# Decoder layer with routed experts: half the rope projections, a lane shuffle, quadrant masks, and new engine orders in the last tiles

**Profile.** One profiled execution on the slowest core, in us unless ns is written; L12 is line 12 of the kernel. 1 busy time (PEld: TensorE's weight loads), 2 busy tenths in 40 slices (PEclk: granted clock), 3 DMA queues, 4 the chain that ended last, 5 costly groups with the idle time before them and its releaser, 6 DMA issues. The chain is left out here.

```text
span 225.2 us, 6795 instructions
## 1 busy us (share of the span) xinstructions
PE 196.1 (87%) x2197; PEld 146.9 (65%) x2197; DVE 177.4 (79%) x579; ACT 115.8 (51%) x331; POOL 89.0 (40%) x161
## 2 busy tenths in 40 slices
PE   4978799999999999999999997987459999999920
PEld 1354476586686685685685774754229999999920
DVE  3236777888888888878999997889857999999950
ACT  2133553564654654554555653532046888888810
POOL 1024412522522522432423456655615155555551
PEclk9999999999999999999999999799755999999985
DMA  6632544534634666722212010010122133311000
GB/s 203 234 87 70 138 144 127 176 79 135 177 86 127 189 160 163 170 78 77 54 49 74 17 32 12 27 47 18 47 42 55 38 88 96 80 37 32 32 16 0
DMA packets 22594, 19.79 MB, mean 88 GB/s; under 512 B 6151, under 2 KB 17420, under 8 KB 22560
## 3 DMA queue, kind: packets, MB, share of 16 engines
q1 hardware_dynamic: 21024, 16.85, 27.9%
q0 software_dynamic: 1248, 2.12, 2.9%
q10 hardware_dynamic: 288, 0.39, 0.5%
HBM read 15.70 MB, written 4.10 MB: 88 GB/s over the span
## 5 line engine op out<-in xcount | busy, mean ns | idle before, releaser
L1189 POOL TENSOR_SCALAR ve<-mv 128x1 f32<-128x1 f32 x32 | 6.1, 191 | 70.8 <-DVE mv L853 42.3
L1255 POOL DMA_INDIRECT out<-res,xs x23 | 22.3, 970 | 23.6 <-DVE res L1168 22.1
L835 DVE TENSOR_REDUCE sc_max<-ps_sc 128x16 f32<-128x1024 f32 x16 | 19.5, 1222 | 12.8 <-PE ps_sc L432 12.8
L743 ACT ACTIVATE kbd<-qkt,cst 128x128 f32<-128x128 f32 x64 | 20.4, 390 | 10.6 <-POOL qkt L1237 10.6
L432 PE MATMUL ps_sc<-kbd,qkt 32*64 32x256 f32 x256 | 21.1, 398 | 5.2 <-ACT kbd L743 3.2
L645 PE MATMUL ps_sc<-w_sb,ht_sb 128*128 x184 | 24.8, 278 | 0.2 <-issue 0.2
L645 PEld LDWEIGHTS ps_sc<-w_sb,ht_sb 128*128 128x128 f32 x184 | 22.9, 196 | 0.4 <-issue 0.4
L707 ACT ACTIVATE p_sb<-s_sb,s_nmax 128x512 f32<-128x512 f32 x16 | 11.5, 720 | 22.4 <-DVE s_nmax L818 22.4
L699 ACT ACTIVATE pbt<-ps_bt 128x512 f32<-128x512 f32 x32 | 17.4, 595 | 10.9 <-PE ps_bt L469 10.9
L1248 POOL DMA_INDIRECT pages<-x,place_i x16 | 16.2, 1013 | 13.6 <-DVE place_i L1042 10.0
L512 PE MATMUL ps_s<-kt_sb,xt 128*128 128x512 f32 x32 | 19.3, 689 | 1.7 <-DMA xt<-in_x_t 1.7
(11 more groups left out here) (175 smaller groups left out, 471.7 us busy)
## 6 DMA issues: line engine op xcount, KB each, us to landing
x_and_scale<-in_x_and_scale SPq DMA_DIRECT2D x15, 320.0 KB, 3.4
near_sb<-in_w SPq DMA_DIRECT2D x8, 256.0 KB, 2.5
w_sb<-in_w SPq DMA_DIRECT2D x8, 256.0 KB, 3.9
pages<-blank SPq DMA_DIRECT2D x23, 65.0 KB, 3.7
xs<-pages SPq DMA_DIRECT2D x23, 65.0 KB, 1.9
xt<-in_x_t SPq DMA_DIRECT2D x16, 64.0 KB, 3.1
ct<-in_ctx_t SPq DMA_DIRECT2D x16, 64.0 KB, 1.9
mk<-in_mask SPq DMA_DIRECT2D x16, 32.0 KB, 1.9
```

What stands on the lines that cost most here:

```text
L743: mm = nc.scalar.activation(kbd[p.place][:, :, h, :], qkt[p.place][:, P:2 * P].rearrange("p (n k) -> p n k", n=2), ACT.Copy, scale=cst[:, ...
L835: nc.vector.tensor_reduce(sc_max[:, :], ps_sc[:, :].rearrange("p (h k) -> p h k", k=S), AX.X, ALU.max).then_inc(scmax_ready, 1)
L1255: pool.indirect_dma_start(out, bass.IndirectOffsetOnAxis(xs[done.index][:, D:D + 1].bitcast(U32), 0), res[done.place][:, :], None, bounds_ ...
```

**Starting point.**

| | before |
|---|---|
| measured, median of 3 | 227.4 us |
| the profiled execution's own time | 227.02 us |
| its span in the profile | 225.2 us |
| PE (TensorE) busy | 196.1 us, 87% |
| DVE (VectorE) busy | 177.4 us, 79% |
| ACT (ScalarE) busy | 115.8 us, 51% |
| POOL (GpSimd) busy | 89.0 us, 40% |
| PE busy, 60 to 110 us | 49.10 of 50 us |
| PE busy, 145 to 160 us | 10.26 of 15 us |
| PE busy, 160 to 172 us | 7.94 of 12 us, granted clock 0.52 |

**Reference program.**

```python
# 1: attention to 512 fixed keys, scores scaled per column by values of x
qk = einsum('bsd,btd->bst', x, k) * scale[:, None, :]
x = layernorm(x + softmax(qk) @ v)
# 2: cross attention to ctx: 16 heads of 8 features, rope on q and k, key mask
qh, kh = rope(heads(x @ Wq)), rope(heads(ctx @ Wk))   # rope turns the pairs (even, odd)
score = where(mask == 0, -10000., qh @ kh.T / sqrt(8))
x = layernorm(x + merge(softmax(score) @ heads(ctx @ Wv)) @ Wo + bo)
# 3: each row goes to one of 8 experts (argmax of the router), weighted by its probability
h = relu(x @ W1[e] + b1[e])
x = layernorm(x + gate * (h @ W2[e] + b2[e]))
```

**Change tried.** Rope needs each projected value and its neighbour in the pair. Before, the neighbours came from a second projection with swapped weight columns; now VectorE multiplies one projection by the cosines and by the sines, and a lane shuffle swaps neighbours in the second product. The mask goes in by four 64 x 64 matmuls in the four quadrants of TensorE, from a mask twice as wide. Pool does the second normalisation in the slots that still have a tile in `a`. The second sum, its moments and its root have two buffers each. From the slot of the last first scores (a = 15) on, every engine has an order of its own for each slot. In the full slots the order changes on TensorE at three places: the keys' projection comes before the scores, the transposition of x2 between the two halves of the scores.

```diff
-                    for n in range(2):
-                        keep = mb[q.place][:, :].unsqueeze(1).to_broadcast([P, HEADS // 2, S])
-                        mm = nc.tensor.matmul(ps_sc[:, n * BANK:(n + 1) * BANK], ident_bf[:, :], keep, start=True,
-                                              stop=False)
+                for far in range(2):
+                    for n in range(2):
+                        held = (n ^ far) * S
+                        keep = spread(mb[q.place][held:held + S, far * S:(far + 1) * S], 1, [S, HEADS // 2, S])
+                        mm = nc.tensor.matmul(ps_sc[n * S:(n + 1) * S, far * BANK:(far + 1) * BANK],
+                                              ident_bf[held:held + S, held:held + S], keep, start=True, stop=False,
+                                              tile_position=(held, n * S))
...
-                    for n in range(2):
-                        nc.tensor.matmul(ps_p[:, (2 * n + 1) * P:(2 * n + 2) * P], w_qk[:, 2 * n + 1, :],
-                                         ct[p.place][:, :], start=True, stop=True)
+                nc.tensor.matmul(ps_p[:, P:2 * P], w_qk[:, 1, :], ct[p.place][:, :], start=True, stop=True)
...
+            def full_slot(a, p, q, r, w, c):          # TensorE
...
                 if q:
+                    set_mask(q)
                 if p:
+                    project_keys(p)
                 if q:
+                    near_scores(q)
+                if c:
+                    transpose_x2(c)
+                if q:
+                    far_scores(q)
...
+                elif r:
+                    transpose_scores(r)
+                    rank(1)
+                    attend(r)
                     keep_warm(1, ps_bt[:, 0:BANK])
+                    transpose_x2(c)
+                    project_out(w)
+                    router(c)
+                elif w:
+                    project_out(w)
+                    keep_warm(2, ps_bt[:, 0:BANK])
+                    transpose_x2(c)
+                    router(c)
...
+            for j in range(2):                        # ScalarE, ahead of the experts
+                copy_near(Tile(0, j, RING), act.value_load(expert_of[0:1, j:j + 1], min_val=0, max_val=E - 1))
+            exp_logits(NB - 1)
...
-                nc.vector.tensor_tensor(rope_cs[:, :], ps_p[:, :], cst[:, C_COS:C_COS + 4 * P],
+                nc.vector.tensor_tensor(rope_cs[:, :].rearrange("p (n c) -> p n c", n=2),
+                                        spread(ps_p[:, 0:2 * P], 1, [P, 2, 2 * P]),
+                                        cst[:, C_COS:C_COS + 4 * P].rearrange("p (n c) -> p n c", n=2),
                                         ALU.mult).then_inc(rope_ready, 1)
+
+            def swap_pairs(p):
+                dve.wait_ge(rope_ready, p.done)
+                nc.vector.stream_shuffle(rope_cs[:, 2 * P:4 * P], rope_cs[:, 2 * P:4 * P],
+                                         [lane ^ 1 for lane in range(32)]).then_inc(pairs_swapped, 1)
...
                 if c:                                 # VectorE, full slot
                     add_router_bias(c)
-                if w:
-                    normalise2(w)
+                if p:
+                    swap_pairs(p)
                 first_sum(a)
...
                 elif p:
+                    normalise1(p)
                     sums_inverted(w)
                     attended(w)
-                    normalise1(p)
-                    carry_on(0)
...
                 elif q:
                     sums_inverted(w)
                     attended(w)
+                    carry_on(0)
...
-                    carry_on(1)                       # VectorE, slot r
+                    page_ends(1)
+                    last = Tile((w.index + 1) // 2, (w.index + 1) % 2)
+                    sums_inverted(last)
+                    attended(last)
                     second_sum(w)
                     second_moments(w)
                     add_router_bias(c)
+                    second_sum(last)
+                    second_moments(last)
+                elif w:
+                    carry_on(1)
                     pages_with_room()
+                    normalise2(Tile((w.index - 1) // 2, (w.index - 1) % 2))
+                    full_pages()
+                    add_router_bias(c)
                     normalise2(w)
...
                     if w:                             # Pool, full slot
                         root2(w)
                     if p:
                         rope_sum(p)
+                    if w:
+                        normalise2(w)
...
+                elif p:
+                    mask_as_number(p)
+                    add_out_bias(p)
+                    scatter(1)
+                    scatter(2)
+                    rope_sum(p)
+                    root2(w)
+                    for t in range(3, 6):
+                        scatter(t)
+                elif q:
+                    for t in range(6, BATCHES[0][1]):
+                        scatter(t)
+                    root2(w)
+                elif r:
+                    for t in range(BATCHES[1][0], BATCHES[1][0] + 3):
+                        scatter(t)
+                    root2(w)
+                elif w:
+                    root2(w)
+                    for t in range(BATCHES[1][0] + 3, BATCHES[1][1]):
+                        scatter(t)
```

More of the change, by code:

```diff
@@ L141, in decoder_kernel @@
         ct = [sb(f"ct{n}", [P, P]) for n in range(2)]
-        mk = [sb(f"mk{n}", [P, S], I32) for n in range(2)]
+        mk = [sb(f"mk{n}", [P, 2 * S], I32) for n in range(2)]
         x1b = sb("x1b", [P, NT * D])
@@ L149, in decoder_kernel @@
         ident_bf = sb("ident_bf", [P, P], BF16)
-        mb = [sb(f"mb{n}", [P, S], BF16) for n in range(2)]
+        mb = [sb(f"mb{n}", [P, 2 * S], BF16) for n in range(2)]
         sc_max = sb("sc_max", [P, HEADS])
@@ L165, in decoder_kernel @@
         ve1 = sb("ve1", [P, 1])
-        ve2 = sb("ve2", [P, 1])
+        ve2 = [sb(f"ve2_{n}", [P, 1]) for n in range(2)]
         tri_bf = sb("tri_bf", [P, P], BF16)
@@ L513, in keys_scores, with set_mask @@
                                  stop=True).then_inc(s_ready, 1)
[L515 to L522, removed]
+            def set_mask(q):
+                if isinstance(q.index, int) and q.index == 0:
+                    pe.wait_ge(setup_done, SETUP)
+                pe.wait_ge(mb_ready, q.done)
+                wait_before(pe, sd_ready, q)
+                for far in range(2):
[5 more added lines that the diff above has]
+                                              tile_position=(held, n * S))
+                mm.then_inc(mask_set, 1)
@@ new lines, in project_keys, with near_scores @@
+            def project_keys(p):
+                if isinstance(p.index, int) and p.index == 0:
+                    pe.wait_ge(proj_in, PROJ)
+                pe.wait_ge(ctx_in[p.place], (p.group + 1) * 32)
+                wait_before(pe, rope_ready, p)
+                nc.tensor.matmul(ps_p[:, P:2 * P], w_qk[:, 1, :], ct[p.place][:, :], start=True, stop=True)
+            def near_scores(q):
+                pe.wait_ge(kbd_ready, q.index * 2 + 2)
+                pe.wait_ge(mask_set, q.done)
+                score_rows(q, (0, 2)).then_inc(sc_half, 1)
@@ new lines, in far_scores, with transpose_x1, transpose_x2 @@
+            def far_scores(q):
+                pe.wait_ge(sc_half, q.done)
+                score_rows(q, (1, 3)).then_inc(sc_ready, 1)
+            def transpose_x1(p):
+                pe.wait_ge(x1_ready, p.done)
+                nc.tensor.transpose(ps_x1t, x1[p.place][:, :], ident).then_inc(x1t_ready, 1)
+            def transpose_x2(c):
+                pe.wait_ge(x2_ready, c.done)
+                if c.index >= NT - 4:
+                    pe.wait_ge(rope_ready, NT)
+                    wait_before(pe, x2t_copied, c)
+                nc.tensor.transpose(ps_x2t, x2[:, c.index, 0:D], ident).then_inc(x2t_ready, 1)
@@ new lines, in values @@
+            def values(q, c):
+                wait_before(pe, v_copied, q)
+                if c:
+                    wait_before(pe, log_copied, c)
+                if c and c.index == BATCHES[0][1] + 1:
+                    pe.wait_ge(rank_copied, 1)
+                for n in range(2):
+                    for m in range(2):
+                        mm = nc.tensor.matmul(ps_v[m * S:(m + 1) * S, n * (D // 2):(n + 1) * (D // 2)],
+                                              ct[q.place][:, n * S:(n + 1) * S], w_v[:, m, :], start=True,
+                                              stop=True, tile_position=(0, m * S))
+                mm.then_inc(v_ready, 1)
@@ new lines, in project_out, with project_queries, router @@
+            def project_out(w):
+                pe.wait_ge(ao_ready, w.done)
+                nc.tensor.matmul(ps_wo(w), ao[:, :], w_o, start=True, stop=True).then_inc(wo_ready, 1)
+            def project_queries(p, c):
+                pe.wait_ge(x1t_copied, p.done)
+                if c:
```

(205 more changed lines are left out.)

167 lines of the change are left out of this document (64 added, 103 removed).

**Forecast.** The prediction took the ring from scores to spread keys (about 8.1 us), above TensorE's 7.6, to bound the slot. From 227.4 us it subtracted 5 (slots) and 4.5 (tail): 218.0 us, range 212.0 to 222.5.

**After the run.** Faster: a run takes 3.7% less time than it did.

The kernel after takes 218.81 us (median of 4 runs, 218.52 to 220.48) against 227.58 us before on the same chip: a ratio of 0.9626, with a 95% interval of 0.9577 to 0.9675. That is 8.8 us less; 218.0 us had been forecast.

The account below looks back on a forecast made before the run.

Parts of the forecast that it names:

- 5 us for the slots: Full slots: 0.4 us saved a slot over some 13 slots, not the 12 us of TensorE's saving alone.
- 4.5 us for the tail: Tail: last normalisation some 2.5 us earlier, plus perhaps 2 us from the moved carry and earlier weight copies.
- the ring: Full slot: scores, row maximum, DVE, Pool, ACT's key spreading, next scores; goes from 7.9 to about 8.1 us, above TensorE.
- The shuffle: In the ring of a full slot: lengthens it by an estimated 0.35 us, half of the 0.66 us product.
- The 0.4 us from transposing x2 between the halves of the scores: In the ring: some 0.4 us shorter, as an x2 transposition replaces the keys' projection between the score halves.
- TensorE's saving: Full slot on TensorE: less work for projections and mask, from 8.55 us to about 7.6 us a slot.
- From the queries' projection to the router: Full slot on TensorE: the queries' removed projection saves about 0.3 us.
- Around the scores: Full slot on TensorE: the keys' removed projection saves about 0.35 us, as four key records span 0.71 us.
- The third term: Mask on TensorE: four quadrant matmuls for two full ones (0.59 us) save another 0.3 us if quadrants overlap.
- two sum buffers: Tail: both tiles are ready when Pool's scatters end, so the last normalisation comes some 2.5 us earlier.
- the carry: Tail: taken off the path of the next-to-last scores; with the earlier weight copies it brings perhaps 2 us.
- a ring above 8.8 us by contention: Slower case: shuffle and Pool's added work contend, 13 slots lose 0.3 us each, tail wins nothing; 231 us, chance 0.06.

**Why the prediction was right in its sum and wrong in its limits.**

**The main cause.** TensorE sets the length of a full slot, the time from one tile's row maximum (VectorE's maximum over a tile's scores) to the next one's, and the change takes 0.61 us out of its 8.55. With the two removed projections done again as dead work, the slot went from 7.94 to 8.39 us and the kernel from 218.81 to 223.31 us. In the trace of a kernel that differs from after only in one tail step of VectorE (span 216.5 us; no load came late in it), the stretch from the first row maximum to that of tile 13 falls from 109.81 to 103.38 us, 6.4 of the 8.7 us between the spans. The rest lies between the row maxima of tiles 13 and 14 (9.32 to 7.84 us, 1.5 us) and from the last row maximum to the end (77.46 to 76.75 us, 0.7 us). By runs the split is 4.9 and 3.9: with the new orders of the tail alone the kernel took 223.7 us. That kernel gains 1.6 us from the last row maximum to the end (75.84 us), of which the whole change keeps 0.7. The forecast had 5 us for the slots and 4.5 us for the tail; by the traces it is 6.4 and 2.2, so that the sum came out within 1 us partly by luck.

**The step that failed first: which limit ends last.** The prediction had TensorE at 7.6 us a slot and the ring at 8.1, and counted on the ring: scores release the row maximum, then come VectorE's subtraction and rope product, Pool's sum and ScalarE's spreading of the keys, for which the next scores wait. It is the other way round: TensorE takes 7.94 us. With the shuffle left out, the keys were ready 0.24 us earlier and the slot stayed at 7.94 us. The ring came to 7.7 us. The forecast 8.1 lies near the slot's 7.94 only because both limits were off, one too short and one too long. The shuffle costs 0.44 us and not 0.35, yet from the row maximum to the spread keys the way grew from 5.89 (122.69 to 128.58) to 6.15 us (68.54 to 74.69), by 0.26 us where 0.6 was forecast: before, Pool's sum waited anyway until its root for the second norm was done (the rope product ended at 126.22, the sum began at 126.53), and now that root (from 71.87) runs while VectorE shuffles (from 72.12). The 0.4 us from transposing x2 between the halves of the scores is as forecast (scores to row maximum: 1.96 us before, 1.57 after). With the old order on TensorE the slot takes 8.02 us, and the keys are spread 0.04 us after the mask ends: there the two limits are level, and no run shows the ring ahead.

**TensorE's saving, mis-sized in three terms.** The forecast took 0.95 us off TensorE's slot; 0.61 came. From the queries' projection to the router it fell from 0.45 to 0.22 us (0.23 saved, 0.3 forecast). Around the scores the keys' projection took 0.64 us between the halves; now the transposition of x2 takes 0.25 us there, and 0.10 us falls away where x2 stood before. The halved projection fills the time in which the mask's end was handed to the scores. That makes 0.5 us, for which 0.35 was forecast. The third term is the mask.

**The mask went the wrong way.** The forecast let quadrants that overlap save 0.3 us. They overlap: four matmuls of 400 ns span 0.41 us. But in the trace their weight loads, and the next one, no longer run ahead under other matmuls, and from the matmul in front to the scores it is 1.82 us against 1.71 with two full matmuls. With those in an otherwise unchanged kernel the slot was 7.84 us and the time 216.83 us, so this part costs about 0.1 us a slot. That the loads are the reason is read from the trace. The Trainium skill says in "TensorE: Matmul & The Clock Gate", section "Part 3: Packing small matmuls — row/col tiling", that tiles of the array can run several matmuls at once; the trace agrees with that (0.41 us for four of 0.40), and the slot shows that the span of the matmuls alone is not the cost.

**The tail: near in size by itself, mostly wrong in reasons.** Forecast were 2.5 us from two sum buffers for the last two tiles and 2 us from the carry (the update of the page counts after a batch) and the weight copies; the tail brought 3.9 us alone, and 2.2 us in the whole change. The two buffers bring the last normalisation 1.4 us forward, but the experts do not wait for it: they wait for the last scatter's landing (2.27 us) and a page's load (1.89 us). And the second root, which now comes early, stands ahead of Pool's last two scatters, so that the last one starts 0.84 us later behind the last row maximum (14.19 against 13.35 us). With the sums one after the other again, and one warm-up matmul moved behind the router in place of two ahead of it, the kernel took 219.02 us, the same within the spread of the runs; that run does not isolate the buffers. The carry also gains nothing where it is: put back, 218.37 us. What the timeline shows is ScalarE: the weight copies, which the forecast did name, and a table load, which it did not. No run put these back. ScalarE and TensorE before and after, ahead of the experts:

```profile
167.12 1.28 ACT L790 ACT_TABLE_LOAD   x1
168.42 0.20 ACT L790 ACTIVATE std<-eps 128x1 f32<-128x1 f32 x1
168.53 0.25 ACT L756 COPY xst<-ps_p 128x128 f32<-128x128 f32 x1
168.67 0.73 ACT L763 COPY near<-near_sb 128x644 f32 x1
169.45 1.23 PE L632 MATMUL ps_s<-xst,near 128*128 128x128 f32 x4 [1.12 <-ACT near L763]
```

```profile
158.79 1.38 ACT L872 COPY near<-near_sb 128x644 f32 x2 [0.64 <-issue]
...
161.23 0.45 PE L703 MATMUL ps_p<-cst,xs 128*128 128x128 f32 x1 [0.53 <-DMA xs<-pages]
...
161.72 0.27 ACT L879 COPY xst<-ps_p 128x128 f32<-128x128 f32 x1 [1.42 <-PE ps_p L703]
...
162.43 0.48 PE L703 MATMUL ps_vl<-cst,xs 128*128 128x128 f32 x1 [0.56 <-DMA xs<-pages]
...
162.70 1.06 PE L714 MATMUL ps_s<-xst,near 128*128 128x128 f32 x4
...
164.44 1.28 ACT L891 ACT_TABLE_LOAD   x1
```

Before, the first page was transposed at 166.43 and then waited 3.0 us for the table load, a square root and the weight copy. Now the weight copies are done (160.17) before the page is transposed (161.23), the table load comes behind the first expert matmuls, and only 1.5 us lie between. The last 0.7 us of these are a wait for the second page, which TensorE transposes first (162.43): the first page's copy was ready at 161.99. The page itself comes 0.65 us later behind the last row maximum (19.34 against 18.69 us), so that 0.9 us are left. The table load is 1.28 us in both traces; the Trainium skill gives 1283 ns for it in "ScalarE: Activation LUTs", section "What ACT_TABLE_LOAD costs", and the trace agrees.

The other 1.5 us, between the row maxima of tiles 13 and 14, go with the new order on VectorE in the slot of the last first scores: with the tail's orders alone the stretch is 7.66 us, so the orders do it. There the rope product stands ahead of the subtraction, the first sum ahead of both, and the scores begin 6.16 us behind the row maximum of tile 13 in place of 6.49; VectorE, which before was still at the carry until 140.98 when the scores had ended at 139.95, is then waiting for the scores. Pool now also does the second normalisation in that slot, which took VectorE 0.74 us before, behind a wait of 0.87 us for Pool's root. Which of these moves counts was not tried.

**What was right.** The expert part keeps its length: 55.75 us from the first expert matmul to the end before, 56.0 after. The way to a slower kernel, a ring above 8.8 us by contention, is not there: Pool's normalisation takes 0.80 us and the doubled mask 0.66; the normalisation ends at 74.17 for a transposition at 75.50, and the mask is done 6.3 us before it is used.

**What to carry to other kernels.**

When two limits lie within half a microsecond, a forecast of which one will lead needs each hand-over worked out in its new place; do not add up durations of the records alone. A wait that the profile puts down to one engine may be another's hand-over: here 0.16 us were put down to the keys, and the same 0.16 us stood behind the mask where the keys had long been ready. To tell the limits apart on the chip, lengthen one by dead work and shorten the other by leaving a step out. Ahead of a new phase, look at what every engine still has to do when the first data land: table loads and copies that need no data can be moved out of that gap, and bringing one input forward gains nothing while the experts' start waits for another.

**What had not been expected of the hardware.**

Four 64 x 64 matmuls at once were slower in place than two full ones (1.82 against 1.71 us). The 64-wide weight loads did not run ahead under the full matmul: they came 1.05 us behind its start, against 0.54 us for the full ones.

The first expert pages run below the full clock (1.00 is 2.4 GHz, 0.50 is 1.2 GHz; a share between is a mix of the two), and how far differs between kernels whose expert programs are the same. From the first expert matmul to the second page's second product it was 6.26 us before (granted clock 0.63), 6.51 us after (0.57), 5.51 us with the tail's orders alone (0.75) and 5.80 us with the mask by two full matmuls (0.65). In the 8 to 9 us ahead of it TensorE was busy 5.13, 5.93, 4.50 and 4.82 us, so the busier ones did not get the higher clock. What decides it stays open; the stretch is up to 1 us longer than with the tail's orders alone, which may be why the whole change keeps only 0.7 of their 1.6 us behind the last row maximum.
